# A LoRA layer ahead of a mixture layer on one core: the first stage's groups block by block over the contraction

## The edit

In groups 1 to 6 TensorE goes block by block: the low part as before, then block 0 over all four quarters, block 1, rank product 0, block 2, rank product 1, block 3, rank product 2, rank product 3. `low_lo_ready` is waited for ahead of the first rank product. `x_used` of a quarter is raised by block 3's product of that quarter. Groups 0 and 7 keep the old order; group 7 now stands behind the loop as code of its own.

ScalarE: in groups 1 to 6 `low_high` comes ahead of all four of next x's high parts instead of behind the first.

VectorE: in groups 1 to 6 `low_lo` follows `low` directly; the four quarters of next x's low part come ahead of the sum of block 2 instead of ahead of all sums (group 0: ahead of block 0's, as before). The weight chunks' low parts stand behind `low_lo`, one group later than before: groups 2 to 6 convert chunks 2g-4 and 2g-3 there, and group 6 converts its own two at its end as well.

```diff
--- before.py
+++ after.py
@@ -484,11 +484,13 @@
 
             def group(g, n, loaded, weights=None):
 
+                if g > 0:
+                    low_high(g)
                 for k in range(KD):
                     if k == 0:
                         act.wait_ge(x_loaded[(n + 1) % XB], loaded)
                     next_x_high(g + 1, (n + 1) % XB, k)
-                    if k == (KD - 2 if g == 0 else 0):
+                    if g == 0 and k == KD - 2:
                         low_high(g)
                 if weights is not None:
                     for c in weights:
@@ -808,7 +810,7 @@
                     nc.vector.transpose(turned[:, sample].rearrange("p (j k a) -> p k j a", j=NQ, k=KD),
                                         xg[n][:, sample].rearrange("p (k j b) -> p k j b", k=KD, j=NQ)).then_inc(turn_done, 1)
 
-            def group(g, n, weights=None, first=False, last=False, sorting=None):
+            def group(g, n, weights=(), weights_behind=(), first=False, last=False, sorting=None):
 
                 dve.wait_ge(low_done, g + 1)
                 if not first:
@@ -818,16 +820,16 @@
                                         low_ps[:, :].rearrange("p (s t) -> p s t", s=GS),
                                         lora_w[:, bass.ds(g * GS, GS)].unsqueeze(2).to_broadcast([P, GS, S]),
                                         ALU.mult).then_inc(low_scaled, 1)
-                if not first and not last:
-                    x_low(g + 1, (n + 1) % XB, 0)
                 dve.wait_ge(low_hi_ready, g + 1)
                 subtract(low_lo[:, :], low[:, :], low_hi[:, :]).then_inc(low_lo_ready, 1)
-                if not last:
-                    for k in range(0 if first else 1, KD):
-                        x_low(g + 1, (n + 1) % XB, k)
-                else:
+                for c in weights:
+                    weight_low(c, chunk(raw, c % FIRST_RING), 0)
+                if last:
                     x1_low(0, 0)
                 for m in range(KD):
+                    if not last and m == (0 if first else 2):
+                        for k in range(KD):
+                            x_low(g + 1, (n + 1) % XB, k)
 
                     dve.wait_ge(base_done, g * KD + (m + 1))
                     nc.vector.scalar_tensor_tensor(xk(xg[n], m), base_ps[m][:, :].rearrange("p (s t) -> p s t", s=GS),
@@ -836,9 +838,8 @@
                 turn(g, n)
                 if sorting is not None:
                     sorting()
-                if weights is not None:
-                    for c in weights:
-                        weight_low(c, chunk(raw, c % FIRST_RING), 0)
+                for c in weights_behind:
+                    weight_low(c, chunk(raw, c % FIRST_RING), 0)
 
             l0_low(0)
             dve.wait_ge(x_first[0], 16)
@@ -856,7 +857,8 @@
             dve.wait_ge(base_b_loaded, 16)
             group(0, 0, first=True, sorting=first_expert)
             for g in range(1, G - 1):
-                group(g, g % XB, weights=(2 * g - 2, 2 * g - 1),
+                group(g, g % XB, weights=(2 * g - 4, 2 * g - 3) if g > 1 else (),
+                      weights_behind=(2 * g - 2, 2 * g - 1) if g == G - 2 else (),
                       sorting={1: sort_samples, 2: find_runs, 3: make_words, 4: make_run_table}.get(g))
             group(G - 1, 1, last=True)
 
@@ -1063,13 +1065,43 @@
                     product(base_ps[m][:, :], l0_hi[:, w], l0_lo[:, w], low_hi[:, :], low_lo[:, :], False, True).then_inc(base_done, 1)
 
 
+            def group_by_blocks(g):
+
+                def tokens(buf):
+                    return buf[:, :].rearrange("p (s t) -> p s t", s=GS)
+
+                def rank_part(m):
+
+                    pe.wait_ge(low_lo_ready, g + 1)
+                    w = slice(KD * L0C + m * P, KD * L0C + (m + 1) * P)
+                    product(base_ps[m][:, :], l0_hi[:, w], l0_lo[:, w], low_hi[:, :], low_lo[:, :], False, True).then_inc(base_done, 1)
+
+                pe.wait_ge(low_scaled, g)
+                for k in range(KD):
+                    pe.wait_ge(x_lo_ready, g * KD + (k + 1))
+                    a = slice(k * L0C, k * L0C + ER)
+                    got = product(tokens(low_ps), l0_hi[:, a], l0_lo[:, a], xk(x_hi, k), xk(x_lo, k), k == 0, k == KD - 1)
+                got.then_inc(low_done, 1)
+                for m in range(KD):
+
+                    pe.wait_ge(x1_made, g * KD + (m + 1 - KD))
+                    for k in range(KD):
+                        w = slice(k * L0C + ER + m * P, k * L0C + ER + (m + 1) * P)
+                        got = product(tokens(base_ps[m]), l0_hi[:, w], l0_lo[:, w], xk(x_hi, k), xk(x_lo, k), k == 0, False)
+                        if m == KD - 1:
+                            got.then_inc(x_used, 1)
+                    if m > 0:
+                        rank_part(m - 1)
+                rank_part(KD - 1)
+
             pe.wait_ge(warm_ready, 1)
             for n in range(WARM):
                 nc.tensor.matmul(bank[5 + n % 3][:, :].rearrange("p (a n) -> p a n", a=N // P), warm[:, :],
                                  warm[:, :].unsqueeze(1).to_broadcast([P, N // P, P]), start=True, stop=True)
             group(0, 0, first=True)
-            with pe.Fori(1, G) as g:
-                group(g, None)
+            with pe.Fori(1, G - 1) as g:
+                group_by_blocks(g)
+            group(G - 1, None)
 
             def weights_low(s, c):
```

## The program it belongs to

```
x = x + (x @ W_base.T + b_base + 2.0 * lora)      # 512 -> 512
    lora[b,t,o] = sum over e, r of  (x @ As.T)[b,t,e,r] * w[b,e] * Bs[e,o,r]     # 8 experts, rank 16: 128 columns
x = x + down(silu(up(x)) * gate(x))               # one of 8 experts for a sample, argmax of cond_8; hidden width 1024
```

## Where the time went without the edit

| | |
|---|---|
| median of 3 runs | 664.67 us (664.54 to 664.84) |
| profiled execution | 663.37 us, of which the span of its trace is 661.7 us |
| PE (matmul) | 657.3 us busy, 99%, 2888 matmuls |
| PEld (weight load, beside PE) | 541.8 us, 82% |
| DVE (VectorE) | 366.5 us, 55% |
| ACT (ScalarE) | 299.4 us, 45% |
| POOL (GpSimd) | 53.7 us, 8% |
| DMA | 146.49 MB, 221 GB/s in the mean |

### Its profile

One profiled execution on the slowest core, in us unless ns is written; L12 is line 12 of the kernel. 1 busy time (PEld: TensorE's weight loads), 2 busy tenths in 40 slices (PEclk: granted clock), 3 DMA queues, 4 the chain that ended last, 5 costly groups with the idle time before them and its releaser, 6 DMA issues.

```text
span 661.7 us, 11235 instructions
## 1 busy us (share of the span) xinstructions
PE 657.3 (99%) x2888; PEld 541.8 (82%) x2888; DVE 366.5 (55%) x508; ACT 299.4 (45%) x436; POOL 53.7 (8%) x109
## 2 busy tenths in 40 slices
PE   9999999999999999999999999999999999999998
PEld 6888888888888888888888888888888888888886
DVE  4888887652357364736334736334748594635634
ACT  5232333322456364636335635335557574536533
POOL 0000000003002100300000300000303030100000
PEclk9999999999999999999999999999999999999999
DMA  8588988648978865886335885336889898843332
GB/s 284 136 266 260 301 252 259 210 132 263 320 239 265 291 190 174 269 275 185 111 111 177 295 271 161 111 111 201 288 267 379 291 362 313 253 153 116 105 118 87
DMA packets 80195, 146.49 MB, mean 221 GB/s; under 512 B 7217, under 2 KB 45362, under 8 KB 78258
## 3 DMA queue, kind: packets, MB, share of 16 engines
q1 hardware_dynamic: 60816, 82.73, 39.4%
q0 software_dynamic: 13888, 54.53, 24.8%
q10 hardware_dynamic: 5474, 9.06, 4.0%
HBM read 104.35 MB, written 41.94 MB: 221 GB/s over the span
## 4 chain that ended last, share of the span: by engine, by line
PE 99%; ACT 0%; issue 0%; POOL 0%; POOLq 0%
PE bank L1011 33%; PE bank L1013 33%; PE bank L1012 33%; PE bank L1068 1%; ACT row L573 0%; PE bank L1028 0%; PE bank L1030 0%; PE bank L1032 0%; POOL warm L379 0%; POOLq L1158 0%
## 5 line engine op out<-in xcount | busy, mean ns | idle before, releaser
L530 ACT ACTIVATE bank<-bias 128x512 f32 (+1 forms) x128 | 76.6, 600 | 99.1 <-DVE hidden L880 74.1
L1011 PE MATMUL bank<-w_hi,x_split_even 128*128 128x512 f32 x256 | 99.6, 389 | 0.0
L1012 PE MATMUL bank<-w_lo,x_split_even 128*128 128x512 f32 x256 | 99.6, 389 | 0.0
L1013 PE MATMUL bank<-w_hi,x_split_even 128*128 128x512 f32 x256 | 99.6, 389 | 0.0
L1011 PE MATMUL bank<-w_hi,x_split_odd 128*128 128x512 f32 x256 | 99.6, 389 | 0.0
L1012 PE MATMUL bank<-w_lo,x_split_odd 128*128 128x512 f32 x256 | 99.6, 389 | 0.0
L1013 PE MATMUL bank<-w_hi,x_split_odd 128*128 128x512 f32 x256 | 99.6, 389 | 0.0
L1011 PE MATMUL bank<-w_hi,hid_split 128*128 128x512 f32 x240 | 93.4, 389 | 0.0
L1012 PE MATMUL bank<-w_lo,hid_split 128*128 128x512 f32 x240 | 93.4, 389 | 0.0
L1013 PE MATMUL bank<-w_hi,hid_split 128*128 128x512 f32 x240 | 93.4, 389 | 0.0
L546 ACT ACTIVATE hid_split<-late 128x1024 fp32r<-128x1024 f32 x30 | 31.9, 1062 | 131.9 <-PE bank L1013 77.3
(11 more groups left out here) (120 smaller groups left out, 880.6 us busy)
## 6 DMA issues: line engine op xcount, KB each, us to landing
raw<-l_w POOLq DMA_DIRECT2D x42, 512.0 KB, 5.4
raw_late<-l_w POOLq DMA_DIRECT2D x42, 512.0 KB, 8.7
late<-hid_scratch SPq DMA_DIRECT2D x124, 128.0 KB, 2.9
nat_scratch<-turned SPq DMA_DIRECT2D x32, 256.0 KB, 4.7
bias<-l_b POOLq DMA_DIRECT2D x8, 1024.0 KB, 6.8
hid_scratch<-late SPq DMA_DIRECT2D x16, 512.0 KB, 3.7
row<-nat_scratch SPq DMA_DIRECT2D x32, 256.0 KB, 3.1
out<-row SPq DMA_DIRECT2D x32, 256.0 KB, 2.1
```

Source lines behind the costliest of these rows:

```text
L530: nc.scalar.activation(q_ps[q][:, :], bias[:, bass.ds((run % 2) * BIAS + q * N, N)], ACT.Copy).then_inc(q_seeded, 1)
L1011: nc.tensor.matmul(dst, still_hi, moving_hi, start=first and not onto, stop=False, skip_group_check=onto)
L1012: nc.tensor.matmul(dst, still_hi, moving_lo, start=False, stop=False, skip_group_check=onto)
L1013: return nc.tensor.matmul(dst, still_lo, moving_hi, start=False, stop=last, skip_group_check=onto)
```

## On the chip

New time over old: 1.0083, so slower.

The changed kernel takes 669.66 us (median of 4, 668.99 to 669.78) where the kernel before took 664.61 on the same occasion: ratio 1.0083, interval 1.0071 to 1.0095, so 4.7 to 6.3 us more. A second set of runs gave 670.08 against 664.04 us, 1.0091 (1.0076 to 1.0107). The forecast was 670.2.

What follows compares the result with a forecast made beforehand. TensorE was taken to bound the kernel, busy 657.3 of 661.7 us without gaps. Stalls of 1.56, 0.89, 1.78 and 1.34 us in groups 1, 2, 3 and 5 add 5.57 to 664.67: 670.2 us, range 668.5 to 673.3.

Steps and rivals of the forecast that it cites:

- TensorE has no gap, so nothing to gain: TensorE never waits behind its start, so reordering a group's 72 matmuls can't gain; any added stall reaches the end whole.
- Where low_lo is asked for and when it can be there: First rank product of groups 1 to 6: asked for 8.16 us in instead of 13.60; four stalls, together 5.57 us.
- The aside that the conversions left ahead of low: VectorE's two weight conversions, if left ahead of low, would cost 2.27 us in each of groups 2, 3 and 5.
- From low_lo to the matmul: Delay from low_lo's end on VectorE to the first rank product: 0.20 us taken, between readings of 0.17 and 0.29.
- Rival (a), the weights' DMA: Groups 4 and 6: late w_hi holds low_hi in ScalarE's queue; stalls 0.6 and 1.0 us more, 671.8 us; chance 0.11.
- Rival (b), the clock: TensorE's clock falls to 1.2 GHz for 4.8 us at each of four stalls: 9.5 us more, 679.7 us; chance 0.06.
- Rival (c), low never late: VectorE between transposes and low: low starts by 5.88 us into every group, nothing lost, 664.7 us; chance 0.05.
- The rule on the spacing: Matmul starts 215.7 ns apart by the skill, not 226.7: rank product asked for 0.40 us earlier, some 671.8 us.
- Behind the stage 525.8 us to the end as now: Sign to look for: everything after the first stage's groups lasts 525.8 us, unchanged from the kernel before.

Runs made afterwards that it cites:

- the other two experiments: Changed kernel with the rank part two blocks behind instead of one: 663.69 us, 0.9993; changed kernel with TensorE's old order in all groups: 666.32 us, 1.0034.

## Looking back

### Why the prediction was right, and where it was off

**TensorE has no gap, so nothing to gain.** Held: two kernels with the block order and without its stalls measure 1.0001 and 0.9993.

**Where low_lo is asked for and when it can be there.** Held: the sorting steps start 4.0 us into the next group in both orders, as the shift of x_lo and the two early sums cancel, and each sorting step keeps its length. The aside that the conversions left ahead of low would cost 2.27 us in groups 2, 3 and 5 holds for the stalls of these three (3.28, 4.11 and 3.72 us between starts, against 1.01, 1.83 and 1.48), but left out groups 4 and 6 and the clock. Stalls forecast and measured: group 1 1.56 and 1.46, group 2 0.89 and 0.89, group 3 1.78 and 1.72, group 5 1.34 and 1.36, groups 4 and 6 none and none.

**From low_lo to the matmul.** The term was 0.20 us; it is 0.16. low_lo of group 1 in VectorE's timeline:

```profile
30.65 0.69 DVE L783 TENSOR_TENSOR low_lo<-low,low_hi 128x512 fp32r<-128x512 f32 x1 [0.69 <-ACT low_hi L476]
```

It ends at 31.34, the weight load and the matmul start at 31.39, and the second matmul at 31.73, which is 0.39 behind low_lo and 0.23 of that a matmul's due. The lower end, 0.17, from the late weight load at full clock, was the better reading; the 0.29 from the start was one at the slow clock. Four times 0.04 makes the 0.14 us between 5.57 and 5.43 within a few hundredths; the starts of low, 0.07 us sooner to 0.08 later in their groups than forecast, cancel.

**Rival (a), the weights' DMA.** It didn't come. ScalarE's timeline in groups 4 and 6 of the changed kernel:

```profile
77.33 1.06 ACT L471 ACTIVATE w_hi<-raw 128x1024 fp32r<-128x1024 f32 x1 [0.18 <-DMA raw<-l_w]
...
81.34 0.63 ACT L476 ACTIVATE low_hi<-low 128x512 fp32r<-128x512 f32 x1 [2.96 <-DVE low L819]
...
110.64 1.06 ACT L471 ACTIVATE w_hi<-raw 128x1024 fp32r<-128x1024 f32 x1 [0.17 <-DMA raw<-l_w]
...
113.75 0.63 ACT L476 ACTIVATE low_hi<-low 128x512 fp32r<-128x512 f32 x1 [2.06 <-DVE low L819]
```

The second w_hi ends at 78.39 and 111.70, 3.4 and 2.7 us into groups 4 and 6 where they were 5.7 and 6.1; low_hi starts at 81.34 and 113.75, right behind low. ScalarE waited 5.2 us for raw in the stage instead of 22.9. Without the stalls, in the kernel with the search moved, it waited 13.4: so a part comes from the time that the stalls give the loads. That the rest comes from x_hi, which now holds ScalarE until later, is my reading and not shown by itself.

**Rival (b), the clock.** It didn't come in the changed kernel: spacings are 0.34 and then 0.23 behind every stall, and the granted clock is 1.00 in every stretch. Its mechanism is real here, though, as the experiment with the conversions ahead shows, and my 2.4 us for a fall are near two of the three measured, 2.5 and 2.6, and above the third, 1.5. The Trainium skill ("TensorE: Matmul & The Clock Gate", "A second HAM failure mode: psum-queue depth-cycling") tells of a bf16 kernel in which frequent short idles between matmul groups made the clock go down and up. In this kernel four stalls of 0.9 to 1.7 us, 17 us and more apart, did not do it, so "this is that case" claimed too much; with the conversions ahead, the three that set two starts 3.3 to 4.1 us apart did.

**Rival (c), low never late.** Refuted in the changed kernel; made true by moving the small steps, it gives 664.04 us.

**The rule on the spacing.** By an estimate from the 215.7 ns of the Trainium skill ("TensorE: Matmul & The Clock Gate", "Wait — 56ns, not 53.3ns?") it would have been 671.8 us. The spacing stayed 0.2267 us, the time is 669.66, and the trace's own number was the one to take.

**What missed.** "Behind the stage 525.8 us to the end as now": it is 526.24 us. The step that failed is that stage 2 has no waits. At the product in question the profile of before had none, but by half a microsecond only. In the changed kernel this down product starts late behind hid_split, the low part of the hidden values, VectorE having waited 8.36 us for a sample's residual to be loaded:

```profile
564.08 0.70 DVE L870 TENSOR_TENSOR bank<-row,bias 128x512 f32<-128x512 f32 x1 [8.36 <-DMA row<-nat_scratch]
564.69 1.22 DVE L896 TENSOR_TENSOR hid_split<-late,hid_split 128x1024 fp32r<-128x1024 f32 x1
...
566.19 0.19 PEld L1013 LDWEIGHTS bank<-w_hi,hid_split 128*128 128x128 f32 x1 [0.46 <-issue]
```

hid_split ends at 564.69 + 1.22 = 565.91, and the matmul before stood at 565.76, 0.44 us ahead of the one that reads hid_split. Before, VectorE and TensorE at the same place:

```profile
558.45 1.22 DVE L894 TENSOR_TENSOR hid_split<-late,hid_split 128x1024 fp32r<-128x1024 f32 x1
...
560.18 0.39 PE L1011 MATMUL bank<-w_hi,hid_split 128*128 128x512 f32 x1
```

It ended at 559.67, and the matmul started without a gap. That hid_split is what is waited for is worked out from these times; in the kernel with the search moved the profile names it. At the same product the wait shows as spacings of 0.31 us in the second run of the changed kernel, 0.61 in the kernel with the search moved and 1.08 in that with the conversions ahead, in the one with the sorting moved 0.42 at an earlier down product, and not at all in the kernels of the other two experiments. So the stalls in stage 1 don't make it, as it comes without them; what decides its size stays open. The profile's 6.2 us are then added up by stretch: 5.53 in the four groups, 0.41 behind the stage, and 0.27 in group 0, where the slow spacing of the start lasts until 6.45 instead of 5.94. The 0.41 and the 0.27 the prediction had at nothing. That 670.2 lies within 0.5 us of both medians, 669.66 and 670.08, is closer than the sum could promise, and partly luck. The timed difference, 5.05 and 6.04 us in the two sets, has the 5.43 inside both its intervals.

### What to carry to other kernels

When the bounding engine has no gaps, a new order of the same work can only lose, and the sum is a table of due times: where in the new order each operand is first asked for, against when its producer's queue reaches it. The producer's own duration (2.1 us here, in the 5.4 us from the last low matmul to the first rank product) says little; what stands ahead of it in an in-order queue decides, and small work placed "at the end" of a group (here small operations on one row of numbers, 2.8 to 3.7 us for three of the four sorting steps) is at the front of the next one's critical path. Moving that work behind the operand cost nothing here and took the stall away.

### What the runs showed of the hardware

A wait costs little beyond itself at full clock: 0.05 us from the end of a VectorE operation to the weight load, and 0.11 us in the second matmul, with up to 0.04 more in the matmuls just behind. It costs more once the clock falls. Here it held through waits that set two starts 1.0 to 2.1 us apart, twelve times of twelve in the runs above, and fell in those of 3.3, 3.7 and 4.1 us, after which matmuls stood 0.43 us apart for 3.5 to 5.6 us. So with the conversions ahead, 9.1 us of stall more than in the changed kernel came with 6.6 us of slow matmuls on top: here the price of a stall wasn't proportional to its length. No run tried a wait between 2.1 and 3.3 us.
